# Cross-attention with routed experts: score matmuls on four column tiles, block transposes on VectorE, and one step pipeline over all batch pairs

## The chip, the cores and the metric

The kernel runs on one core of a Trainium2 chip. Its engines are TensorE (PE: matmuls, with weight loads that may run beside them), VectorE (DVE), ScalarE (ACT), GpSimd (POOL) and SyncE (SP, which here only issues DMAs). Each engine works through its own list of instructions in order; semaphores tie the lists together. The metric is the time of one execution in microseconds of device time. What is computed stays the same.

## What is computed

Eight batches of 100 tokens attend, with 16 heads, to 1444 context rows each; then a gated mixture of 64 experts follows.

```python
def _L0_xattn_ref(inputs_q, inputs_kv, Wq, Wk, Wv, Wo):      # (8,100,256), (8,1444,256)
    q = (inputs_q @ Wq).reshape(b, sq, H, HD) * (1.0 / np.sqrt(HD))     # H = 16, HD = 128
    k = (inputs_kv @ Wk).reshape(b, skv, H, HD)
    v = (inputs_kv @ Wv).reshape(b, skv, H, HD)
    scores = jnp.einsum('bqhd,bkhd->bhqk', q, k)
    attn = jax.nn.softmax(scores, axis=-1)
    ctx = jnp.einsum('bhqk,bkhd->bqhd', attn, v).reshape(b, sq, H * HD)
    return ctx @ Wo
...
x = x + jnp.tanh(g_xattn[0]) * _L0_xattn_ref(_layernorm(x), ctx_2048, Wq, Wk, Wv, Wo)
x = x + jnp.tanh(g_ffn[0]) * _L0_ffn_ref(_layernorm(x), gate_w, w_gate, w_up, w_down, sh_gate, sh_up, sh_down)
```

`_L0_ffn_ref` picks 6 of 64 experts per token, scatters the tokens' rows to the experts (up to 150 each), applies a SwiGLU of width 176 to each and adds the results back, beside one shared SwiGLU.

## The kernel before

**Algebra and precision.** Wq and Wk are folded to M = Wq Wk' per head, Wv and Wo to N = Wv Wo, so that the queries (`q`, 256 long) meet the context itself. Every matmul of the attention is made of three: the f32 operands are split into a high half (f16) and a low half (bf16), and high x high, high x low and low x high are added in PSUM (`products`, L1059). A high half comes from a copy, on ScalarE for what lies in PSUM (`high`, L635), and a low half from a subtraction, on VectorE (`low`, L801).

**Tiles and steps.** A batch has 16 x 100 = 1600 queries: 12 tiles of 128 and one of 64 (`TILES` = 13). Two batches form a pair; a pair runs through `STEPS` = 26 steps, one tile each, and three more steps that only finish. There are four pairs: the first and the last are written out, the two between are a loop. In step s:
- TensorE makes the scores of tile s: 128 queries against 1444 keys, in three PSUM banks, 12 matmuls of 512 columns and 6 of 420 (L1201). It signals `s_twobanks` and `s_scores`.
- VectorE takes the maxima in two pieces (L927, L932, L934), ScalarE the exponential of the whole row in one instruction with its sum (L687), VectorE scales by the inverse sum (L941).
- One step later TensorE transposes the tile's probabilities in 12 blocks of 121 keys (`t_fill`, L1154, instruction L1164), four to a bank; ScalarE and VectorE split each bank into `pt_hi` and `pt_lo` (fills "T").
- Two tiles (once three) form a group; when its probabilities are transposed TensorE adds up probabilities times context in two or three pieces (`weighted_sum`, L1168; which step, `PV`), 72 matmuls per group, which ScalarE and VectorE split to `ut_hi` and `ut_lo`.
- In steps 16 and 28 of a pair (`Y_STEP`) 96 matmuls apply N to all heads of a batch. Routing (`route`, stages 0 to 11) follows in the next steps.
- "q" fills (12 matmuls of 200 columns) make the queries of two heads, "N" fills in the first pair the matrices N. All fills go through two PSUM banks (`stage`), and `take(n)` waits until the one before last has been emptied.

**Other queues.** SP loads the context in 10 pieces per batch through two buffers `raw`; GpSimd splits each piece (`split`, L516) into `ct_hi`, `ct_lo` (keys along the free axis) and `c_hi`, `c_lo` (121 keys on the partitions, `KC` = 12 chunks), scales a routed batch and sends its rows to the experts' table in HBM with six indirect DMAs (`dispatch`, L557). After the context of batch 1 SP also issues five DMAs that write zeros over the experts' table and two sums in HBM (L425 to L431), the first of 9.6 MB. A routing waits for them with `s_zero`, for the first time at step 16. Behind the attention stand the shared and the routed experts, which no part of the change touches.

Of the kernel before, what the change touches and what calls it, by code (L numbers as in the profile page):

```python
# [85 lines left out]
Q_AFTER = {n: AHEAD + n for n in range(H // 2 - AHEAD)}  # L86
AHEAD_EARLY = {27: [(1, 1)]}
AHEAD_LATE = {25: [(0, 0)], 26: [(0, 1), (1, 0)], 28: [(2, 0), (2, 1)]}
TBANKS = KC // 4


def t_fills(s):

    return [("T", s - 1, k) for k in range(TBANKS)] if 1 <= s <= STEPS else []


def q_fills(s):
    return [("q", Q_AFTER[s], c) for c in range(DC)] if s in Q_AFTER else []


def ahead_fills(s, late):
    return [("ahead", hp, c) for hp, c in (AHEAD_LATE if late else AHEAD_EARLY).get(s, [])]
# [8 lines left out]
N_AT = {3 + n // 2: [n - n % 2, n - n % 2 + 1] for n in range(H)}


def n_fills(s, first):
    return [("N", h, 0) for h in N_AT.get(s, [])] if first else []


FIRST_FILL = {}
for _s in range(STEPS + 3):
    for _f in t_fills(_s) + q_fills(_s) + n_fills(_s, True) + ahead_fills(_s, False) + ahead_fills(_s, True):  # L120
        FIRST_FILL[_f] = len(FIRST_FILL)
assert len(FIRST_FILL) == FILLS + H and H % 2 == 0

LAST_FILL = {}
for _s in range(STEPS + 3):
    for _f in t_fills(_s) + q_fills(_s):
        LAST_FILL[_f] = len(LAST_FILL)
assert FILLS % 2 == 0 and FILLS == H // 2 * DC + TBANKS * STEPS

# [1259 lines left out]
```

## Time and profile before

| | |
|---|---|
| median of three runs | 1465.06 us (1455.3 to 1469.01) |
| the profiled execution | 1468.43 us; span from first to last instruction 1466.5 us |
| TensorE matmuls | 1401.7 us busy (96% of the span), 10336 |
| VectorE | 817.5 us (56%) |
| ScalarE | 573.2 us (39%) |
| GpSimd | 426.5 us (29%) |
| chain that ended last | TensorE 86%, VectorE 4%, DMA 3%, issue 3%, ScalarE 2% |
| mean granted clock of TensorE | 0.979 of 2.4 GHz |

Busy time says how long an engine had an instruction in work. Matmuls are pipelined, so a row's duration is longer than its distance to the next row's start; rates are read from the starts. The chain is followed back from the last instruction to what released it. "[12.3 <-X]" behind a row is idle time before it and what ended it. SPq and ACTq are DMA issues of these engines; their duration is the time for which the issuing queue was held.

### The profile page before, as it was taken

What the parts mean: (1) busy time and instruction counts of PE and PEld (TensorE: products, weight loads), DVE (VectorE), ACT (ScalarE), POOL (GpSimd) and SP (SyncE); (2) the same over time, 40 slices, a digit from 0 to 9 for tenths busy, and PEclk for the clock granted to TensorE, in tenths of its full rate; (3) what the DMA queues carried; (4) which work ended last, traced back from release to release, by engine and by line L of the source; (5) the groups of instructions that cost most, each with busy time, mean ns of one, the idle gap of its engine ahead of it and who ended that gap; (6) DMA issues with size and microseconds to landing.
All of it is one profiled execution on the core that took longest, in us unless ns stands there. A gap on an engine that the chain in (4) does not pass through costs nothing.

```text
span 1466.5 us, 28089 instructions
## 1 busy us (share of the span) xinstructions
PE 1401.7 (96%) x10336; PEld 1021.8 (70%) x10432; DVE 817.5 (56%) x1660; ACT 573.2 (39%) x1140; POOL 426.5 (29%) x389
## 2 busy tenths in 40 slices
PE   7999999999999999999999999999999899999992
PEld 5677677786776877677677786776876666656651
DVE  6666646637676465466746737665465334455441
ACT  4444423424343233243324324343242326666661
POOL 4620006014101410150105014001111117777783
PEclk9999999999999999999999999999999969999996
DMA  7599402001100110030002001100000528999984
GB/s 238 163 255 96 82 1 85 6 23 52 39 2 22 52 40 5 22 87 1 23 4 87 1 26 56 42 1 22 20 7 18 162 61 200 231 229 229 217 194 90
DMA packets 123317, 116.96 MB, mean 80 GB/s; under 512 B 40829, under 2 KB 109113, under 8 KB 123209
## 3 DMA queue, kind: packets, MB, share of 16 engines
q1 hardware_dynamic: 106633, 97.91, 26.4%
q0 software_dynamic: 15696, 16.74, 6.7%
q8 instruction: 75, 1.23, 0.4%
q10 hardware_dynamic: 880, 0.82, 0.2%
q14 instruction: 33, 0.27, 0.1%
HBM read 82.79 MB, written 32.62 MB: 79 GB/s over the span
## 4 chain that ended last, share of the span: by engine, by line
PE 86%; DVE 4%; DMA 3%; issue 3%; ACT 2%; SPq 1%; POOLq 0%; DVEq 0%; POOL 0%; ACTq 0%
PE ps L1063 63%; PE ps L1164 9%; PE ps L1324 5%; PE ps L1323 4%; PE ps L1299 2%; ACT probs L687 2%; PE ps L1269 1%; DMA moe_sum<-eo,xe 1%; PE ps L1148 1%; DVE part_max L927 1%; DVE pt_lo L804 1%; DMA x<-x_rows 1%; DMA w_raw<-in_wk_t 1%; DVE q_lo L804 1%; PE ps L1088 0%
## 5 line engine op out<-in xcount | busy, mean ns | idle before, releaser
L638 ACT ACTIVATE pt_hi<-ps 121x512 f16<-121x512 f32 (+1 forms) x312 | 170.8, 579 | 521.1 <-PE ps L1164 520.8
L1063 PE MATMUL ps<-pt_hi,c_hi 121*128 121x256 f16 (+1 forms) x1152 | 320.1, 278 | 1.6 <-DVE ut_lo L951 1.6
L1063 PE MATMUL ps<-pt_hi,c_lo 121*128 121x256 f16 (+1 forms) x1152 | 319.5, 277 | 0.0
L1063 PE MATMUL ps<-pt_lo,c_hi 121*128 121x256 bf16 (+1 forms) x1152 | 319.4, 277 | 0.0
L1063 PE MATMUL ps<-ct_hi,q_hi 128*128 128x512 f16 (+3 forms) x624 | 229.6, 368 | 7.5 <-ACT probs L687 4.2
L1063 PE MATMUL ps<-ct_hi,q_lo 128*128 128x512 f16 (+3 forms) x624 | 228.6, 366 | 5.3 <-issue 0.2
L804 DVE TENSOR_TENSOR pt_lo<-ps,pt_hi 121x512 bf16<-121x512 f32 (+1 forms) x312 | 198.9, 664 | 60.4 <-ACT pt_hi L638 58.9
L616 POOL DMA_INDIRECT moe_sum<-eo,xe x128 | 190.4, 1487 | 82.8 <-issue 42.6
L927 DVE TENSOR_REDUCE part_max<-ps 128x1 f32<-128x1024 f32 (+1 forms) x104 | 127.2, 1223 | 133.2 <-PE ps L1063 131.7
L1063 PE MATMUL ps<-ct_lo,q_hi 128*128 128x512 bf16 (+2 forms) x528 | 192.3, 364 | 0.0
L562 POOL DMA_INDIRECT xn_rows<-row,scat_u x48 | 48.3, 1006 | 469.7 <-DVE scat_u L902 400.2
L1164 PEld LDWEIGHTS ps<-ident,probs 128*121 128x121 f32 (+1 forms) x1248 | 157.9, 183 | 28.5 <-issue 8.2
L1164 PE MATMUL ps<-ident,probs 128*121 128x128 f32 (+1 forms) x1248 | 172.6, 274 | 1.9 <-DVE pt_lo L804 1.7
L687 ACT ACTIVATE probs<-ps,neg_max 128x1444 f32<-128x1444 f32 (+1 forms) x104 | 151.7, 1459 | 53.9 <-DVE neg_max L934 53.6
L1063 PEld LDWEIGHTS ps<-pt_hi,c_hi 121*128 121x128 f16 x1152 | 112.5, 98 | 27.7 <-issue 2.7
L1063 PEld LDWEIGHTS ps<-pt_lo,c_hi 121*128 121x128 f16 x1152 | 113.0, 98 | 23.5
L1063 PEld LDWEIGHTS ps<-pt_hi,c_lo 121*128 121x128 bf16 x1152 | 112.6, 98 | 19.0
L941 DVE TENSOR_SCALAR probs<-probs,row_inv 128x1444 f32<-128x1444 f32 (+1 forms) x104 | 107.8, 1036 | 3.7
L1063 PEld LDWEIGHTS ps<-ct_hi,q_lo 128*128 128x128 bf16 (+1 forms) x624 | 61.3, 98 | 66.0 <-issue 0.5
L1063 PEld LDWEIGHTS ps<-ct_hi,q_hi 128*128 128x128 f16 (+1 forms) x624 | 61.6, 99 | 60.8 <-issue 6.5
L549 POOL TENSOR_TENSOR rstd<-std,minus_half 100x1 f32<-100x1 f32 x8 | 4.5, 567 | 337.0 <-DVE std L851 337.0
L979 DVE TENSOR_TENSOR xet_lo<-ps,xet_hi 128x300 bf16<-128x300 f32 x64 | 30.1, 471 | 117.2 <-ACT xet_hi L724 111.5
(160 smaller groups left out, 2325.9 us busy)
## 6 DMA issues: line engine op xcount, KB each, us to landing
wgu<-in_egu_t SPq DMA_DIRECT2D x64, 352.0 KB
raw<-in_ctx_cols SPq DMA_DIRECT2D x32, 361.0 KB
raw<-in_ctx_rows SPq DMA_DIRECT2D x40, 242.0 KB
xe<-xn_rows SPq DMA_DIRECT2D x64, 150.6 KB
xn_rows<-row SPq DMA_DIRECT2D x1, 9600.0 KB
wd<-in_ed_t SPq DMA_DIRECT2D x64, 88.0 KB
wd<-in_ed_t SPq DMA_DIRECT2D x64, 64.0 KB
xn_rows<-row SPq DMA_DIRECT2D x1, 2400.0 KB
```

The costliest lines, as they stand in the source:

```text
L562: nc.gpsimd.indirect_dma_start(xn_rows[:, :], bass.IndirectOffsetOnAxis(ap=scat_u[0:S, j, k:k + 1], axis=0), row[0:S, j], None).then_inc(s ...
L616: nc.gpsimd.indirect_dma_start(moe_sum[k % 2][:, :], bass.IndirectOffsetOnAxis(ap=xe[:, k, h, D:D + 1].bitcast(U32), axis=0), eo[:, k % NO ...
L638: nc.scalar.activation(dst, src, ACT.Copy, scale=scale).then_inc(s_hi, 1)
L687: nc.scalar.activation(probs[0:m, s % 2, 0:KV], scores[0:m, 0:KV], ACT.Exp, bias=neg_max[0:m, s % 2:s % 2 + 1], scale=1.0, accum_out=row_s ...
L804: nc.vector.tensor_tensor(dst, src, hi, ALU.subtract).then_inc(s_free, 1)
L927: nc.vector.tensor_reduce(part_max[0:m, 0:1], scores[0:m, 0:1024], AX.X, ALU.max, negate=True).then_inc(s_part, 1)
L941: nc.vector.tensor_scalar(probs[0:m, s % 2, 0:KV], probs[0:m, s % 2, 0:KV], row_inv[0:m, col], PSCALE, ALU.mult, ALU.mult).then_inc(s_norm, 1)
L979: nc.vector.tensor_tensor(xet_lo[:, k2], stage[:, k2, 0:DC * CAP].rearrange("p (c t) -> p c t", c=DC), xet_hi[:, k2], ALU.subtract).then_i ...
L1063: ins = nc.tensor.matmul(dst, l, r, start=first and n == 0, stop=last and n == len(steps) - 1)
L1164: ins = nc.tensor.transpose(stage[0:KP, bank, c * 128:c * 128 + m], probs[0:m, t % 2, (4 * k + c) * KP:(4 * k + c + 1) * KP], ident[0:m, 0:m])
L1323: nc.tensor.matmul(dst[:, h * D:(h + 1) * D], hid[:, k2, 0, slots], wd[:, k, 0], start=True, stop=False)
L1324: ins = nc.tensor.matmul(dst[:, h * D:(h + 1) * D], hid[0:FB, k2, 1, slots], wd[0:FB, k, 1], start=False, stop=True)
```

## The change

**Keys on four column tiles.** The 1444 keys are cut into four quarters of 361. A query tile is cut into subtiles of 32 (`QB`, `SUBS`). For one subtile each of the six matmuls becomes four, one for each quarter, with 32 columns of weights placed at column 0, 32, 64 or 96 of the array (`tile_position`), whose results lie on partitions 0 to 31, 32 to 63, and so on. A subtile takes one PSUM bank, four banks hold a tile, and subtile k of the next tile waits only for exponential k of this one. `pt` has chunks of 32 keys of each quarter, 12 chunks of 4 x 32.

**Transposes on VectorE.** The 12 transposes on TensorE and their split go. VectorE transposes 32 x 32 blocks of all probabilities of a tile in one instruction from `probs` to `pt` (`turn_over`), ScalarE makes `pt_hi` of it (`probs_high`), GpSimd `pt_lo` (`probs_low`). There is one `pt`; the transpose of the next tile waits for `probs_low` of this one (`s_plo`).

**Softmax across partitions.** A row's maximum and sum now lie on four partition groups. VectorE reduces per quarter, combines by two small operations and copies the result to the four groups (`largest`), likewise the sums (`sums`); scaling by the inverse sum moves to ScalarE (`normalise`, four instructions).

**One pipeline.** The three finishing steps of a pair are gone but for the last: weighted sums, projection and routing that belong behind step 25 are done in steps 0 to 15 of the next pair (`events_at`). q fills for the next pair lie in steps 14 to 25; all fills use one bank. Context is loaded in 14 smaller pieces and split one or two a step (`PIECE_AT`).

**Zeros.** The five DMAs of zeros move from SP to ScalarE's queue, into step 2 of the first pair (`zero_tables`).

```diff
-KC = 12
-KP = -(-KV // KC)
+QB = 32
+KG = 128 // QB
+KQ = KV // KG
+KC = -(-KQ // QB)
...
+            def zero_tables():
+
+                sc.wait_ge(s_z, 2)
+                groups = xn_rows[0:DUMP].rearrange("(p r) d -> p r d", p=128)
+                sc.dma_start(groups[:, :, 0:D], row[:, 0:1, 0:D].to_broadcast([128, SP_, D])).then_inc(s_zero, 16)
+                sc.dma_start(groups[:, :, D + 1:RW], row[:, 0:1, 0:E].to_broadcast([128, SP_, E])).then_inc(s_zero, 16)
...
+            def normalise(i, s):
+
+                sc.wait_ge(s_inv, i * STEPS + s + 1)
+                m = tile_subs(s)
+                for k in range(m):
+                    ins = nc.scalar.activation(probs[:, k, 0:KQ], probs[:, k, 0:KQ], ACT.Copy, scale=row_inv[:, k:k + 1])
+                ins.then_inc(s_norm, 1)
...
+                sc.wait_ge(s_turn, i * STEPS + s + 1)
...
+                nc.scalar.activation(pt_hi[g % 2][:, :, off:off + m], pt[:, :, 0:m], ACT.Copy).then_inc(s_phi, 1)
...
+                pool.wait_ge(s_phi, i * STEPS + s + 1)
+                pool.sem_inc(s_seen, 1)
+                nc.gpsimd.tensor_tensor(pt_lo[g % 2][:, :, off:off + m], pt[:, :, 0:m], pt_hi[g % 2][:, :, off:off + m], ALU.subtract).then_inc(s_plo, 1)
...
+            def turn_over(i, s):
+
+                m = tile_subs(s)
+                dve.wait_ge(s_norm, i * STEPS + s + 1)
+                if not (isinstance(i, int) and i == 0 and s == 0):
+                    dve.wait_ge(s_plo, i * STEPS + s)
+                nc.vector.transpose(pt[:, :, 0:m * QB].rearrange("p b (k q) -> p k b q", q=QB),
+                                    probs[:, 0:m, :].rearrange("p k (b q) -> p k b q", q=QB)).then_inc(s_turn, 1)
...
+                    for n, (l, r) in enumerate(steps):
+                        for g in range(KG):
+                            ins = nc.tensor.matmul(scores[g * QB:(g + 1) * QB, k], l, r[:, g, 0:KQ], start=n == 0, stop=n == len(steps) - 1,
+                                                   tile_position=(0, g * QB))
...
-                    for c in range(4):
-                        ins = nc.tensor.transpose(stage[0:KP, bank, c * 128:c * 128 + m],
-                                                  probs[0:m, t % 2, (4 * k + c) * KP:(4 * k + c + 1) * KP], ident[0:m, 0:m])
...
+                            if s > 0 and k < tile_subs(s - 1):
+                                pe.wait_ge(s_exp, i * (STEPS * SUBS - SUBS) + subs_before(s - 1) + k + 1)
```

On TensorE, in a middle step of the first pair, the kernel before has the last score matmuls of a tile, transposes of the tile before between them, then the weighted sum:

```order
L1063 MATMUL ps<-ct_hi,q_lo 128x512
L1063 MATMUL ps<-ct_hi,q_hi 128x512
L1063 MATMUL ps<-ct_lo,q_hi 128x512
L1063 MATMUL ps<-ct_hi,q_lo 128x512
L1164 MATMUL ps<-ident,probs 121x128 [waits s_free,s_norm]
L1164 MATMUL ps<-ident,probs 121x128 x3
L1164 MATMUL ps<-ident,probs 121x128 [waits s_free]
L1164 MATMUL ps<-ident,probs 121x128 x3
L1063 MATMUL ps<-ct_hi,q_hi 128x420
L1063 MATMUL ps<-ct_lo,q_hi 128x420
L1063 MATMUL ps<-ct_hi,q_lo 128x420
L1063 MATMUL ps<-ct_hi,q_hi 128x420
```

In the changed kernel the last two thirds of a subtile's score matmuls stand directly before an N fill and the weighted sum (x4: one for each quarter):

```order
L1278 MATMUL ps<-ct_hi,q_hi 32x361 [waits s_exp]
L1278 MATMUL ps<-ct_hi,q_hi 32x361 x3
L1278 MATMUL ps<-ct_lo,q_hi 32x361 x4
L1278 MATMUL ps<-ct_hi,q_lo 32x361 x4
L1278 MATMUL ps<-ct_hi,q_hi 32x361 x4
L1278 MATMUL ps<-ct_lo,q_hi 32x361 x4
L1278 MATMUL ps<-ct_hi,q_lo 32x361 x4
L1264 MATMUL ps<-n_lo,n_hi 128x256 [waits s_free,s_wn]
```

The transposes have gone from TensorE, and a wait on the exponential stands ahead of each subtile instead of each tile.

On VectorE a whole step of the kernel before reads, from the first maximum to the N fills:

```order
L927 TENSOR_REDUCE part_max<-ps 128x1 [waits s_twobanks]
L804 TENSOR_TENSOR pt_lo<-ps,pt_hi 121x4x128 [waits s_hi] x2
L932 TENSOR_REDUCE part_max<-ps 128x1 [waits s_scores]
L934 TENSOR_TENSOR neg_max<-part_max 128x1 [waits s_part]
L804 TENSOR_TENSOR pt_lo<-ps,pt_hi 121x4x128 [waits s_hi]
L939 RECIPROCAL row_inv<-row_sum 128x1 [waits s_exp]
L941 TENSOR_SCALAR probs<-probs,row_inv 128x1444 [waits s_inv]
```

and a whole step of the changed one, with the transpose of the tile before behind the two reductions:

```order
L1044 TENSOR_REDUCE part_max<-ps 128x2 [waits s_scores] x2
L1028 STREAM_TRANSPOSE pt<-probs 128x4x12x32 [waits s_plo,s_norm]
L1000 TENSOR_TENSOR two_max<-part_max 64x4 [waits s_part]
L1002 TENSOR_TENSOR neg_max<-two_max 32x4 [waits s_two]
L1005 COPY neg_max<-neg_max 32x4 [waits s_quad]
L1005 COPY neg_max<-neg_max 32x4 x2
L1012 TENSOR_TENSOR two_sum<-part_sum 64x4 [waits s_exp]
L1014 TENSOR_TENSOR row_sum<-two_sum 32x4 [waits s_tsum]
L1016 RECIPROCAL row_sum<-row_sum 32x4 [waits s_qsum]
L1019 TENSOR_SCALAR row_inv<-row_sum 32x4 [waits s_rec]
L1019 TENSOR_SCALAR row_inv<-row_sum 32x4 x3
```

`pt_lo` has moved from VectorE to GpSimd, and the scaling of `probs` to ScalarE; the maxima of a tile stand behind the transpose of the tile before, which waits for GpSimd (`s_plo`) and ScalarE (`s_norm`).

On SP's queue the kernel before issues the zeros between the last pieces of batch 1's context and the first loads of the routing:

```order
L402 DMA raw<-in_ctx_rows 121x256 [waits s_split]
L403 DMA raw<-in_ctx_rows 113x256
L425 DMA xn_rows<-row 9600x1x256 [waits s_z]
L426 DMA xn_rows<-row 9600x1x64
L427 DMA xn_rows<-hotpos 9600x1x1
L430 DMA moe_sum<-row 950x1x256 x2
L432 DMA gate_w<-in_gate_t 128x2x64
```

In the changed kernel they stand on ScalarE's, at the end of step 2 and ahead of step 3:

```order
L770 ACTIVATE probs,part_sum<-ps,neg_max 128x361 [waits s_turn,s_max]
L770 ACTIVATE probs,part_sum<-ps,neg_max 128x361 x3
L690 ACTIVATE q_hi<-ps 128x2x200 [waits s_full]
L746 ACTIVATE pt_hi<-pt 128x12x128 [waits s_turn]
L722 DMA xn_rows<-row 9600x1x256 [waits s_z]
L723 DMA xn_rows<-row 9600x1x64
L724 DMA xn_rows<-hotpos 9600x1x1
L727 DMA moe_sum<-row 950x1x256 x2
L735 ACTIVATE probs<-probs,row_inv 128x361 [waits s_inv]
L735 ACTIVATE probs<-probs,row_inv 128x361 x3
L690 ACTIVATE q_hi<-ps 128x2x200 [waits s_full]
L770 ACTIVATE probs,part_sum<-ps,neg_max 128x361 [waits s_turn,s_max]
```

The five DMAs are now followed, on the same queue, by the scaling of tile 2 and the exponential of tile 3.

## Rows read from the trace of the kernel before

**Rows 1.** Busy time of each engine, first to last exponential (x instructions).
```profile
core 0: us, PE busy (x) PEld busy (x) DVE busy (x) ACT busy (x) POOL busy (x), PEclk, DMA share, GB/s
46.70:1115.70 1069.00, 1052.50 (x7820) 794.86 (x7913) 641.79 (x1207) 392.74 (x702) 203.20 (x220) 1.00 0.19 43
```

**Rows 2.** Timeline of TensorE in one step (start us, us, engine line op out<-in xcount).
```profile
402.57 0.38 PE L1063 MATMUL ps<-ct_hi,q_lo 128*128 128x512 f16 x1
402.78 1.03 PE L1164 MATMUL ps<-ident,probs 128*121 128x128 f32 x8
403.65 0.34 PE L1063 MATMUL ps<-ct_hi,q_hi 128*128 128x420 f16 x1
...
404.72 0.27 PE L1063 MATMUL ps<-pt_hi,c_hi 121*128 121x256 f16 x1
404.83 0.27 PE L1063 MATMUL ps<-pt_lo,c_hi 121*128 121x256 bf16 x1
```

**Rows 3.** Chain that ended last, in order of time (start us, us, what).
```profile
379.27 3.50 PE ps L1063 x31
388.17 3.50 PE ps L1063 x31
```

**Rows 4.** Timeline of TensorE, down matmuls of the experts.
```profile
1201.61 0.66 PE L1323 MATMUL ps<-wd,hid 112*75 112x256 f32 x2
1202.19 0.65 PE L1324 MATMUL ps<-wd,hid 64*75 64x256 f32 x2
```

**Rows 5.** Timeline of TensorE, the two small matmuls of a routing.
```profile
298.41 0.19 PE L1134 MATMUL ps<-seen,ones 100*100 100x64 bf16 x1
298.44 0.21 PE L1135 MATMUL ps<-mask,tri 100*100 100x64 bf16 x1
```

**Rows 6.** Timeline of ScalarE in one step.
```profile
403.42 1.08 ACT L638 ACTIVATE pt_hi<-ps 121x512 f16<-121x512 f32 x2 [4.26 <-PE ps L1164]
...
406.51 1.46 ACT L687 ACTIVATE probs<-ps,neg_max 128x1444 f32<-128x1444 f32 x1
407.85 0.20 ACT L687 ACTIVATION_READ_ACCUMULATOR probs<-ps,neg_max 128x1 f32 x1
```

**Rows 7.** Groups of GpSimd by line and shape (busy us, mean ns | idle before).
```profile
L562 POOL DMA_INDIRECT xn_rows<-row,scat_u x48 | 48.3, 1006 | 469.7 <-DVE scat_u L902 400.2 <-issue 68.9 <-DMA xn_rows<-row,scat_u 0.6
...
L600 POOL TENSOR_TENSOR sgu_lo<-sgu,sgu_hi 128x1408 bf16<-128x1408 f32 x1 | 2.9, 2857 | 0.1
```

**Rows 8.** Timeline of VectorE at two places.
```profile
61.88 0.75 DVE L934 TENSOR_TENSOR neg_max<-part_max 128x1 f32<-128x1 f32 x1
...
399.38 0.97 DVE L941 TENSOR_SCALAR probs<-probs,row_inv 128x1444 f32<-128x1444 f32 x1
400.27 0.16 DVE L864 RECIPROCAL esum<-esum 100x1 f32<-100x1 f32 x1
400.58 0.25 DVE L865 TENSOR_SCALAR ex<-ex,esum 100x64 f32<-100x64 f32 x1
```

**Rows 9.** Groups of VectorE by line and shape, the two reductions.
```profile
L927 DVE TENSOR_REDUCE part_max<-ps 128x1 f32<-128x1024 f32 x96 | 117.5, 1224 | 129.0 <-PE ps L1063 128.0
...
L932 DVE TENSOR_REDUCE part_max<-ps 128x1 f32<-128x420 f32 x96 | 56.2, 585 | 0.3 <-PE ps L1063 0.3
```

**Rows 10.** Timeline of GpSimd at the first place of rows 8.
```profile
61.05 1.56 POOL L538 TENSOR_TENSOR ct_lo<-raw,ct_hi 128x722 bf16<-128x722 f32 x1
```

**Rows 11.** Timeline of SP's queue, issues of the tables' zeros.
```profile
77.05 1.13 SPq L425 DMA_DIRECT2D xn_rows<-row  x1
78.22 33.63 SPq L426 DMA_DIRECT2D xn_rows<-row  x1
111.89 29.36 SPq L427 DMA_DIRECT2D xn_rows<-hotpos  x1
141.29 17.04 SPq L430 DMA_DIRECT2D moe_sum<-row  x2
```

**Rows 12.** Line 704, ScalarE's stores (duration ns min/median/max, first and last start).
```profile
L704 ACTq DMA_DIRECT2D x_rows<-x_pair x8: 293/302/611, 219.3 to 1147.3; - x8
```

More of the change, by code:

```diff
@@ L85, with fills_at @@
 AHEAD = 3
[L86 to L102, printed above, removed]
+FIRST_Q = {n: AHEAD + n for n in range(H // 2 - AHEAD)}
+NEXT_Q = {14: 0, 16: 1, 18: 2, 19: 3, 21: 4, 22: 5, 24: 6, 25: 7}
+N_AT = {5 + n // 2: [n - n % 2, n - n % 2 + 1] for n in range(H)}
+def fills_at(s, first, last):
+    out = []
+    if first and s in FIRST_Q:
+        out += [("q", FIRST_Q[s], c) for c in range(DC)]
+    if first:
+        out += [("N", h, 0) for h in N_AT.get(s, [])]
+    if not last and s in NEXT_Q:
+        out += [("next", NEXT_Q[s], c) for c in range(DC)]
+    assert len(out) <= 2
+    return out
+FIRST_FILL = {}
 FILL = {}
-for _s in range(STEPS + 3):
-    for _f in t_fills(_s) + q_fills(_s) + ahead_fills(_s, False) + ahead_fills(_s, True):
+for _s in range(STEPS):
+    for _f in fills_at(_s, True, False):
+        FIRST_FILL[_f] = len(FIRST_FILL)
+    for _f in fills_at(_s, False, False):
         FILL[_f] = len(FILL)
 FILLS = len(FILL)
[L111 to L128, printed above, removed]
+assert FILLS == H // 2 * DC and len(FIRST_FILL) % 2 == 0
 PV = {}
@@ L152, in links_before, with routing_at @@
     return sum(n for at, n in LINKS.items() if at < stage)
-def routing_at(step, first):
+def routing_at(a, drain):
     out = []
     for j, start in ROUTE_AT.items():
-        if 0 <= step - start < ROUTE_STAGES and not (j == 1 and first):
-            out.append((-1 if j == 1 else 0, step - start))
+        if 0 <= a - start < ROUTE_STAGES and not (j == 1 and drain):
+            out.append((j, a - start))
     return out
@@ L681, in pair @@
-                for s in range(ALL_STEPS):
-                    for f in t_fills(s):
+                        high(n, n_hi[:, f[1]].rearrange("p c d -> p (c d)"), fill_bank)
+                    else:
+                        q_high(n, f[1], f[2])
+                for s in range(ALL_STEPS if last else STEPS):
+                    fills = fills_at(s, first, last) if s < STEPS else []
+                    if s == 0 and not first:
+                        normalise(i - 1, STEPS - 1)
+                    elif 0 < s <= STEPS:
+                        normalise(i, s - 1)
+                    for f in fills[0:1]:
@@ new lines, in pair @@
+                for s in range(ALL_STEPS if last else STEPS):
+                    fills = fills_at(s, first, last) if s < STEPS else []
+                    if s < STEPS:
+                        for h in range(tile_subs(s) // 2):
+                            dve.wait_ge(s_scores, i * 2 * HALVES + halves_before(s) + h + 1)
+                            nc.vector.tensor_reduce(part_max[:, 2 * h:2 * h + 2], scores[:, 2 * h:2 * h + 2], AX.X, ALU.max, negate=True).then_inc(s_part, 1)
+                    if s == 0 and not first:
+                        turn_over(i - 1, STEPS - 1)
+                    elif 0 < s <= STEPS:
+                        turn_over(i, s - 1)
+                    if s < STEPS:
+                        largest(i, s)
+                    for f in fills[0:1]:
```

565 lines of the change are left out of this document (301 added, 264 removed).

## The prediction

> **What bounds the kernel now.** I read the sum over the attention stretch first, from the first exponential (46.7 us) to the last (1115.7 us). In these 1069.0 us TensorE is busy for 1052.5 at granted clock 1.00; VectorE has 641, ScalarE 394, GpSimd 203 [rows 1]. Then the timeline of one step: a matmul of 512 columns is followed 0.21 us later, one of 256 columns 0.11 later, and 8 of the 12 transposes of a tile's probabilities occupy 402.78 to 403.65, 0.109 each [rows 2]. That is 0.0042 us per ten columns and 0.0025 per matmul (my fit): 361 columns 0.153, 200 columns 0.086. Scores 3.7 (12 of 512, 6 of 420), transposes 12 x 0.109 = 1.3, weighted sum 3.9 (36 of 256): 8.9 us. The chain that ended last, in order of time, shows steps 8.90 apart and TensorE's line in them [rows 3]: its own work is the period.
>
> **What TensorE loses and gains.** Transposes go: 96 x 1.3 + 8 x 0.7 = 131 us. The eight half tiles cost half the keys' stream instead of all of it: 8 x 1.8 = 15 us. Added: two changes of the array's shape per step. No tiled score exists in the trace; the nearest change of shape is between the down matmuls of 112 and 64 rows, where two passes of 256 f32 columns (twice the 0.107 of 256 f16 columns each, 0.43) repeat every 0.58 us, so 0.15 to 0.16 us stand still at each [rows 4]; 208 changes, 33 us. Net 113 us less.
> The streams: a group of four 32-column matmuls, if the four run at once, takes 0.153 us (2400 groups, 367 us, as now); if they queue, 0.61. Issue is no bar: two small matmuls start 0.03 us apart with a weight load between [rows 5], so eight instructions can fit in 0.15. No row shows whether four tiles stream together. I take 0.153 to 0.23; below 0.23 it changes nothing, as follows.
>
> **The new circle.** What was TensorE's now passes through all engines, and with one buffer `pt` it closes on itself: exp(s), then on ScalarE `probs_high`(s-1), GpSimd `probs_low`(s-1), VectorE's transpose of tile s (which waits for `probs_low`(s-1)), the maxima of s+1 queued behind that transpose, exp(s+1). One turn per step:
> - exp: ScalarE takes 0.60 for 512 columns (a second one 0.49 later) and 1.46 for 1444, 0.92 ns a column [rows 6]. Four of 361 with a read of the accumulator (0.10 of its slot): 4 x 0.43 + 0.2 = 1.9.
> - `ut_hi`, queued between, in 12 of 26 steps 0.6: 0.3. A q copy in 8 of 26: 0.1.
> - `probs_high`, 1536 columns: 0.60 + 1024 x 0.92 ns = 1.5.
> - `probs_low`: the same form on GpSimd with 1408 columns took 2.86 [rows 7]; 1536: 3.1.
> - block transpose of 1536 f32 columns: not in the trace. Below: the scaling of 1444 columns, 0.97 [rows 8], so 1.0. A reduction takes 1.22 for 1024 and 0.58 for 420 [rows 9]: at that rate 1.7. Above: half that rate, should filling and emptying a block not overlap, 3.3. I take 1.7, the slower of the two VectorE rates that the trace has.
> - maxima across quarters: two linked operations and three small copies. Linked small operations start 0.31 apart [rows 8]: 0.6 + 0.5 = 1.1.
> - four hand-overs between engines of about 0.1: 0.4. Waits for GpSimd's port (next paragraph), 0.3 on average.
> Sum: 10.4 us a step, against 8.9 now. Scores of s+1 start when the first exponential of s has ended, 1.4 before the last, and last 3.7, with reductions 0.9 behind; the transpose starts 4.9 after. So scores up to 5.4 us a tile (0.23 a group) are hidden.
>
> Where VectorE reads two operands while GpSimd works it can be held: small operations of one column take 0.16, but the minimum at 61.88 took 0.75 [rows 8], when GpSimd's `ct_lo` ran from 61.05 to 62.61 [rows 10]. The new kernel has four such operations per step, and seven small copies and scalings, just before or behind GpSimd's 3.1 us. The Trainium skill ("SBUF — State Buffer", section Who interferes with whom) says that a VectorE instruction with two SBUF inputs and a GpSimd instruction reading SBUF exclude each other for the whole instruction; by that rule a sum that starts after `probs_low` waits up to 3.1 us. The 0.75 agrees. My margin: the sums need 0.9 + 4 x 0.17 = 1.6 after exp, and `probs_low` starts 1.6 after it. Too close to call; it is a rival.
>
> **The queue that is moved.** `zero_tables` takes five DMAs from SP to ScalarE's queue, in step 2 of the first pair, ahead of `normalise`(2) and exp(3). On SP they held the queue from 77.05 to 158.37: 1.1, 33.6, 29.4 and 17.0 us for the two last [rows 11]. The second waits while the first's 9.6 MB go out. SP had nothing urgent behind it; now behind them stand every later exponential and high half, and for these wait VectorE, GpSimd and TensorE. ScalarE's slack there is 2 (its `normalise` ends 1.5 after `probs_high`, the transpose starts 3.2 after). Cost 81.3 - 2 = 79 us, plus 2 (my estimate: some us at 1.2 GHz) for TensorE's clock after the pause. Lower bound of this cost: nothing, if ScalarE's queue takes descriptors freely; upper: 83.
>
> **The sum.** Per pair 24 steps of 10.4 = 249.6. A half tile saves half of exp, transpose, high and low (4.1), twice: -8.2. Two steps carry the head projection, 96 matmuls of 0.11 = 10.5 us on TensorE: from the end of scores(s) TensorE runs 3.9 + 10.5 + 3.7, then reduction, transpose, maxima, exp and hand-overs 5.9 make 24.0, and exp(s) ended 8.1 after its scores: 15.9 each, 31.8. Two dispatches of six indirect DMAs of 1.0 busy [rows 7], 7.5 with gaps, plus a split of 1.5, exceed GpSimd's free 7.3 by some 2: +4. Pair: 277.2; four: 1108.8. Less 5.5 (the first pair has one projection inside) and 10 (one interval fewer than steps): 1093, against 1069 now: +24. The drain behind the last exponential is TensorE's last sums and projection, as now. The expert part is not touched.
> 1466.5 + 24 + 79 + 2 = 1571.5; the span shown is 1.4 us above the median of the three runs (the whole execution, 1468.4, is 3.4 above it, and lies 1.9 above its span), so 1570.
> Each 0.1 us in the circle is worth 22 x 4 x 0.1 = 8.8 us.
> Splits in smaller pieces (14 for 10, row pieces as four DMAs) cost nothing: a piece needs 1.4 to 1.9 us of GpSimd's 7.3, and SP has 10 us a step; without that cover it would be added to the circle, 1.5 a step. The moved fills cost nothing since TensorE has 1.5 to 2 us to spare per step.
>
> **Rivals.**
> - *ScalarE's queue is not held* (its own ring swallows all five). For it: ScalarE's eight stores of today take 0.3 us each [rows 12]; against: they are 0.1 MB each, and SP's first of 9.6 MB took 1.1 too, only the next one waited. 1570 - 81 = 1489. Range 1430 to 1530, since the circle at 10.1 or less then makes it equal or faster. 14%.
> - *The circle is longer*: the transpose at half rate (+1.6) or sums caught behind `probs_low` (reductions 1.8 and `normalise` come after it, +1.7): 12.1 us a step, 1570 + 150 = 1720. 15%.
> - *The column tiles don't stream together.* Two at a time, the 367 us of scores double and TensorE is the bound again: 1466.5 - 113 + 367 + 81 = 1800; all in turn, three times 367 more, 2535. It decides from 0.23 us a group. 12%. The Trainium skill ("TensorE: Matmul & The Clock Gate", section Part 3: Packing small matmuls) states 2.38 times for three column tiles, and that weight loads overlap running matmuls only where the row group differs; the first would by my estimate give 0.19 a group, hidden; the second speaks for this rival. No row decides.
> - *The other side: TensorE stays the bound and all that it sheds is gained.* Mechanism: the circle turns in less than TensorE's step, which happens only if transpose, maxima and hand-overs together stay 1.2 below my values, decided at a circle of 9.2. Even with ScalarE held: 1466.5 - 113 + 81 = 1435. 4%.
>
> **How the numbers follow.** Forecast 55% (1530 to 1610 alone), the others 14, 15, 12, 4. The range 1480 to 1740 leaves out the fast side of the first rival and the last one (about 10%) and nearly all of the third. Faster than 1% below (about what a measurement can tell from no change): 4 + 4 = 8%; within 1%: 4%; slower: 88%.
>
> **What would show it.** ScalarE's DMA rows in step 2 with durations of tens of us and a TensorE pause of about 75 us near 75 to 155. Steps 10.4 apart, with TensorE waiting for ScalarE's exponential some 1.5 to 2 us in each, and VectorE's transpose waiting for GpSimd. `probs_low` at 3.1, transpose at 1.7. Groups of four score matmuls 0.15 to 0.2 apart. Wrong if TensorE shows no such waits, if the transpose takes 3, or if ScalarE passes its DMAs in some us.

## The result and the profile after

The changed kernel takes 1605.0 us (median of four runs, 1590.4 to 1606.8) beside 1465.0 for the kernel before on the same chip: a ratio of 1.096, 95% interval 1.089 to 1.103. The forecast was 1570 in a range of 1480 to 1740. The profiled execution has a span of 1605.1 us, 138.6 more than before, where 105 were forecast. An execution over 1.5% above the fastest of its kernel is left out of medians and ratios; among the kernels below only e8 has one. I compare spans stretch by stretch:

| stretch | before | after | more | forecast |
|---|---|---|---|---|
| start to first exponential | 46.7 | 48.0 | 1.3 | 0 |
| first to last exponential | 1069.0 | 1202.5 | 133.5 | 105 |
| last exponential to last matmul of the head projection | 30.7 | 33.9 | 3.2 | 0 |
| rest (routing, experts) | 320.0 | 320.7 | 0.7 | 0 |

The page of the kernel after, part 1 and the chain that ended last by engine and by line:
```profile
PE 1316.9 (82%) x16912; PEld 960.9 (60%) x16912; DVE 881.6 (55%) x2380; ACT 806.8 (50%) x1924; POOL 748.5 (47%) x557
...
PE 33%; ACT 17%; DVE 14%; POOL 12%; issue 11%; DMA 7%; ACTq 5%; SPq 1%; POOLq 0%; DVEq 0%
```
TensorE held 86% of the chain before and holds 33% now; ScalarE has gone from 2% to 17, VectorE from 4 to 14, GpSimd from 0 to 12. Busy time from the first to the last exponential (columns as in [rows 1]):
```profile
47.98:1250.45 1202.47, 970.86 (x14338) 734.55 (x14338) 706.23 (x1920) 623.02 (x1482) 508.71 (x378) 0.93 0.20 41
```
TensorE sheds 82 us of work and still the stretch is 133 longer: no engine is full, which is what a circle looks like in this view. One plain step in the chain, in order of time, from the exponential of one tile to that of the next:
```profile
501.44 1.09 ACT probs L770 x4
502.52 1.38 ACT pt_hi L746
...
504.08 3.11 POOL pt_lo L584
...
507.28 0.10 DVE pt L1028
507.38 1.71 issue
509.09 0.17 DVE two_max L1000
...
509.82 0.17 DVE neg_max L1005
...
510.02 0.06 ACT probs L770
```
This exponential began at 500.24, the next at 510.02: 9.78 us, and no TensorE row between them. (Of the transpose's 1.78 the chain shows 0.10 under its name and the rest as "issue".) It answers to [rows 3], where TensorE's line stood in every step of 8.90. What waits for what, in total:
```profile
POOL pt_lo L584 <- ACT pt_hi L746: 667.3, 98, 84.4
ACT probs L770 <- DVE neg_max L1005: 403.1, 104, 10.6
...
DVE pt L1028 <- POOL pt_lo L584: 100.1, 68, 3.3
PE ps L1278 <- ACT probs L770: 92.7, 58, 3.9
```
The last row is TensorE waiting for exponentials, 58 times.

The zeros, in ScalarE's timeline (they answer to [rows 11]):
```profile
73.63 0.69 ACTq L722 DMA_DIRECT2D xn_rows<-row  x1
...
74.36 30.88 ACTq L723 DMA_DIRECT2D xn_rows<-row  x1
105.27 27.57 ACTq L724 DMA_DIRECT2D xn_rows<-hotpos  x1
132.87 22.00 ACTq L727 DMA_DIRECT2D moe_sum<-row  x2
154.92 1.57 ACT L735 ACTIVATE probs<-probs,row_inv 128x361 f32<-128x361 f32 x3 [79.42 <-issue]
```
The queue is held from 73.63 to 154.9, and this one step takes 89.0 us.

The column tiles, in TensorE's timeline (they answer to [rows 2]):
```profile
434.32 0.33 PE L1278 MATMUL ps<-ct_hi,q_lo 128*32 128x361 f16 x4
434.47 0.33 PE L1278 MATMUL ps<-ct_hi,q_hi 128*32 128x361 f16 x4
434.63 0.33 PE L1278 MATMUL ps<-ct_lo,q_hi 128*32 128x361 bf16 x4
```
Four matmuls of 361 columns, their four weight loads with them, every 0.153 us: all four tiles stream together.

### The profile page after: what moved, and what is told of

Same layout as the page of the kernel before. It is cut to its first block, busy times and chain, and to the rows that moved or that the text cites. A ratio compares the mean times of both kernels' runs of the same rounds, so it can differ in the third digit from the quotient of the medians.

```text
span 1605.1 us, 43648 instructions
## 1 busy us (share of the span) xinstructions
PE 1316.9 (82%) x16912; PEld 960.9 (60%) x16912; DVE 881.6 (55%) x2380; ACT 806.8 (50%) x1924; POOL 748.5 (47%) x557
## 4 chain that ended last, share of the span: by engine, by line
PE 33%; ACT 17%; DVE 14%; POOL 12%; issue 11%; DMA 7%; ACTq 5%; SPq 1%; POOLq 0%; DVEq 0%
PE ps L1180 15%; PE ps L1278 12%; POOL pt_lo L584 11%; ACT probs L770 9%; DVE pt L1028 5%; ACT pt_hi L746 5%; DMA moe_sum<-eo,xe 5%; DVE neg_max L1005 3%; PE ps L1421 2%; PE ps L1420 2%; ACTq L723 2%; ACTq L724 2%; ACTq L727 1%; PE ps L1366 1%; ACT ut_hi L778 1%
## 5 line engine op out<-in xcount | busy, mean ns | idle before, releaser
L584 POOL TENSOR_TENSOR pt_lo<-pt,pt_hi 128x1536 bf16<-128x1536 f32 (+1 forms) x104 | 311.5, 2995 | 667.3 <-ACT pt_hi L746 667.3
L770 ACT ACTIVATE probs<-ps,neg_max 128x361 f32<-128x361 f32 x400 | 219.5, 562 | 403.1 <-DVE neg_max L1005 403.1
L1278 PE MATMUL ps<-ct_hi,q_hi 128*32 128x361 f16 x3200 | 279.9, 338 | 99.5 <-ACT probs L770 92.7
L1180 PE MATMUL ps<-pt_hi,c_hi 128*128 128x256 f16 (+1 forms) x1152 | 320.6, 278 | 13.6 <-DVE ut_lo L1066 13.4
L1180 PE MATMUL ps<-pt_lo,c_hi 128*128 128x256 bf16 (+1 forms) x1152 | 319.9, 278 | 0.0
L1180 PE MATMUL ps<-pt_hi,c_lo 128*128 128x256 f16 (+1 forms) x1152 | 319.8, 278 | 0.0
L735 ACT ACTIVATE probs<-probs,row_inv 128x361 f32<-128x361 f32 x400 | 207.2, 607 | 145.0 <-issue 80.3
L1278 PE MATMUL ps<-ct_lo,q_hi 128*32 128x361 bf16 x3200 | 279.0, 337 | 0.0
L1278 PE MATMUL ps<-ct_hi,q_lo 128*32 128x361 f16 x3200 | 277.9, 336 | 0.0
L1028 DVE STREAM_TRANSPOSE pt<-probs 128x1536 f32<-128x1536 f32 (+1 forms) x104 | 178.3, 1715 | 179.7 <-POOL pt_lo L584 100.1
```

Of the source, the lines that this page charges most:

```text
L584: nc.gpsimd.tensor_tensor(pt_lo[g % 2][:, :, off:off + m], pt[:, :, 0:m], pt_hi[g % 2][:, :, off:off + m], ALU.subtract).then_inc(s_plo, 1)
L735: ins = nc.scalar.activation(probs[:, k, 0:KQ], probs[:, k, 0:KQ], ACT.Copy, scale=row_inv[:, k:k + 1])
L770: nc.scalar.activation(probs[:, k, 0:KQ], scores[:, k], ACT.Exp, bias=neg_max[:, k:k + 1], scale=1.0, accum_out=part_sum[:, k:k + 1]).then ...
L1028: nc.vector.transpose(pt[:, :, 0:m * QB].rearrange("p b (k q) -> p k b q", q=QB), probs[:, 0:m, :].rearrange("p k (b q) -> p k b q", q=QB) ...
L1180: ins = nc.tensor.matmul(dst, l, r, start=first and n == 0, stop=last and n == len(steps) - 1)
L1278: ins = nc.tensor.matmul(scores[g * QB:(g + 1) * QB, k], l, r[:, g, 0:KQ], start=n == 0, stop=n == len(steps) - 1, tile_position=(0, g * QB))
```

## The experiments

The first removes the pause, so that the pipeline can be judged alone; the others start from it, but for e4, which starts from the kernel before. The experiments ran in three groups on other chips, and each ratio is to the kernel before in its own group: 1454.7 us beside e1 to e4, 1466.1 beside e5 to e8, 1466.5 beside e9 to e12. The stretch from first to last exponential, read from one profiled execution each, is the cleanest measure; e1 and e12, the same kernel in two groups, are 2 us apart in it. "Caught" is how much longer than 0.16 us VectorE's small operations on maxima and sums lasted, in total; what catches them is told below.

| kernel | median us | ratio to before (95%) | first to last exponential | caught |
|---|---|---|---|---|
| before | 1465 | 1 | 1069.0 | |
| after | 1605.0 | 1.089 to 1.103 | 1202.5 | 30 |
| e1 zeros in pieces | 1520.4 | 1.038 to 1.053 | 1121.6 | 29 |
| e12 the same again | 1513.7 | 1.030 to 1.040 | 1123.6 | |
| e2 two `pt` | 1477.7 | 1.007 to 1.021 | 1077.8 | 59 |
| e3 halves | 1526.7 | 1.043 to 1.054 | 1132.9 | 108 |
| e4 before, zeros on ScalarE | 1549.4 | 1.058 to 1.068 | 1149.3 | |
| e5 maxima first | 1559.2 | 1.058 to 1.073 | 1168.1 | 159 |
| e6 maxima first, PSUM | 1460.2 | 0.992 to 1.001 | 1055.8 | 0 |
| e7 e6 in halves | 1454.9 | 0.990 to 0.998 | 1052.4 | 3 |
| e8 e6, two `pt` | 1444.8 | 0.972 to 0.993 | 1044.5 | 2 |
| e9 low half twice | 1795.8 | 1.218 to 1.236 | 1384.2 | 29 |
| e10 sums in PSUM | 1510.1 | 1.028 to 1.037 | 1106.3 | 15 |
| e11 four products | 1563.7 | 1.060 to 1.075 | 1168.0 | 28 |

**e1: the zeros off ScalarE's queue, in pieces.** On SP, one of 13 pieces behind each context piece of batch 1.
```diff
-                    if first and s == 2:
-                        zero_tables()
...
-            context(1)
+            for k in range(PIECES):
+                context(1, [k])
+                zero_piece(k)
```


> The changed kernel with the zeros of the tables back on SP's queue, in 13 pieces, one behind each context piece of the second batch, so that no piece holds the queue for more than some 8 us. Theory (ScalarE's queue held for 81.3 us costs one step of 89.0 instead of 10): 1605 - 79 = 1526 us, and the interval of steps 2 to 3 of the first pair is 10 to 11 us. Rival (the transfers themselves, or TensorE's clock after the pause, cost most of it): over 1560. Rival (SP held instead, so that GpSimd waits for context pieces): steps 3 to 14 of the first pair at 12 or more, 1545 or more.

The stretch is 80.9 us shorter and the step of 89.0 is one of 10.8. So the pause costs 81 us, and what is left of the increase, 52.6, is the pipeline's. None of the 13 issues held SP for long: the longest, one of the two sums, and the 9600 rows of 4 bytes:
```profile
68.58 1.12 SPq L447 DMA_DIRECT2D xn_rows<-row  x1
...
157.65 0.96 SPq L452 DMA_DIRECT2D moe_sum<-row  x1
...
178.70 0.65 SPq L454 DMA_DIRECT2D xn_rows<-hotpos  x1
```
The last two are not cut: they are whole DMAs of the five. On ScalarE's queue, right behind the others, the 4-byte rows held it for 27.6 us and the two sums for 22.0; here they take 0.65, and 0.96 and 0.79. So it is the distance between the DMAs, and not their number of rows alone, that keeps the queue free. (The context issues behind the first two pieces took 5.9 and 4.7 us; how much of that is due to the zeros I did not separate.)

**e4: only the move of the queue.** The kernel before with `zero_tables` in the same place of ScalarE's list.
```diff
-            sp.dma_start(groups[:, :, 0:D], row[:, 0:1, 0:D].to_broadcast([128, SP_, D])).then_inc(s_zero, 16)
...
+                    if first and s == 2:
+                        zero_tables()
```


> The kernel before, with nothing but the five zero transfers moved from SP's queue to ScalarE's, at the end of step 2 of the first pair. Theory (the queue is held until the transfers' descriptors are taken, and exponentials stand behind): one step of some 88 us instead of 8.9, 1465 + 79 + 2 = 1546 us. Rival (in this kernel ScalarE is idle over half the time, so part is hidden): 1465 to 1500.

1549 us, the stretch 80.3 longer than before, one step of 88.9. The half-idle ScalarE hides almost nothing of the 81, since the next exponential stands behind the DMAs in its list. The medians are 94.8 apart, 14 more than the stretches; up to 12 of them can come from behind the attention (last section), which the edit does not touch.

**e9 and e11: is the circle the limit, and is TensorE not?** e9 works the low half out twice on GpSimd; e11 gives TensorE a third more score matmuls.
```diff
+                nc.gpsimd.tensor_tensor(pt_lo[g % 2][:, :, off:off + m], pt[:, :, 0:m], pt_hi[g % 2][:, :, off:off + m], ALU.subtract).then_inc(s_once, 1)
+                pool.wait_ge(s_once, i * STEPS + s + 1)
```


> The first experiment with GpSimd's low half worked out twice per tile, one after the other, 3.1 us more in full tiles and 1.6 in half ones. Theory (the low half stands whole in the circle, so 0.1 us in it is 8.8 us): 96 x 3.1 + 8 x 1.6 = 310 us, plus some for small operations caught by the longer busy GpSimd: 1520 + 310 = 1830 us, up to 1870. Rival (TensorE or ScalarE is the limit in many steps, the low half is partly hidden): 1650 to 1780.

```diff
-for l, r in ((lh, rh), (lh, rl), (ll, rh))]
+for l, r in ((lh, rh), (lh, rl), (ll, rh), (ll, rl))]
```


> The first experiment with a fourth product of the splits (low of q by low of context) in the scores: 32 groups of four column-tile matmuls instead of 24 per tile, 1.2 us more of TensorE per step, 4.9 instead of 3.7. Theory (the forecast's cover: scores up to 5.4 us a tile lie beside the circle): no change in ordinary steps, 0 to 15 us in all from the steps with the head projection (each has scores in its chain: 8 x 1.2 = 10) and from steps at the lower clock: 1530 us. Rival (TensorE is the limit after all): 100 x 1.2 = 120 us more, 1640.

e9: 261 us more than e12 in the stretch. (The medians are 282 apart; in the profiled executions 13 of the difference lie behind the attention and 5 in the drain.) Plain steps go from 9.8 and 10.3 to 13.0 and 13.5, the whole of the instruction; only steps with the head projection (16.1 to 15.4) and those behind a half tile (10.3 to 9.9) hide it, 31 and 13 us of the 49 that are missing from 310. e11: plain steps stay 9.8 and 10.3 to the tenth, with TensorE now busy in nearly all of such a step (columns as in [rows 1]):
```profile
423.00:433.00 10.00, 9.67 (x184) 7.38 (x176) 5.50 (x15) 6.03 (x17) 5.16 (x4) 1.00 0.11 31
```
What e11 adds to the stretch, 44 us rather than 0 to 15, lies elsewhere: the seven steps with the projection take 2.9 more each (19.0 for 16.1), the step of a half tile 11.2 instead of 9.0, and the first pair 17 us in all. So the cover holds in plain steps and is thinner than I thought where TensorE has other work.

**e2: two buffers for the transposed tile.**
```diff
+        pt = [sb(attn, f"pt{n}", [128, KC, 128]) for n in range(2)]
...
-                if not (isinstance(i, int) and i == 0 and s == 0):
-                    dve.wait_ge(s_plo, i * STEPS + s)
+                if not (isinstance(i, int) and i == 0 and s < 2):
+                    dve.wait_ge(s_plo, i * STEPS + s - 1)
```


> The first experiment with two buffers for the transposed tile, used in turn; the transpose of a tile waits for the low half of the tile before the last. To make room the low halves of the last six head matrices take the places of the first six, so these products use wrong low halves. Theory (the circle closes through the single buffer): the steps get shorter. What is left is a second circle: exponential 2.2, high half of the tile before 1.5, normalise 2.05, transpose 1.8, maxima 0.9, hand-overs 0.4, ut_hi and q copies 0.4 = 9.2 us, against some 10.1: 88 x 0.9 = 79 us less, 1447 us (1420 to 1480). Rival (TensorE's own 8.4 us is all that is left): near 1400. Rival (the single buffer is not what sets the step, but TensorE or ScalarE): 1526 again.

1477.7 us, the stretch 43.8 shorter: the single buffer does close the circle, but of the 79 expected 35 are missing. The column "caught" has risen by 30, from 29 to 59 us, and the seven projection steps take 17.5 to 18.3 us instead of 16.0 to 16.7; how much of either is lost time this run alone does not show, as an operation can be caught beside the circle. What "caught" is shows in one place of e1, VectorE and then GpSimd at the same time:
```profile
580.80 0.50 DVE L1006 TENSOR_TENSOR two_max<-part_max 64x4 f32<-64x4 f32 x1
581.34 0.15 DVE L1008 TENSOR_TENSOR neg_max<-two_max 32x4 f32<-32x4 f32 x1
581.52 1.38 DVE L1011 COPY neg_max<-neg_max 32x4 f32<-32x4 f32 x3
```
```profile
580.68 0.61 POOL L590 TENSOR_SCALAR c_hi<-raw 128x512 f16<-128x512 f32 x1
581.38 1.15 POOL L594 TENSOR_TENSOR c_lo<-raw,c_hi 128x512 bf16<-128x512 f32 x1
```
The minimum of 0.16 us ends at 581.30 with GpSimd's `c_hi` (581.29), the first copy at 582.55 with `c_lo` (582.53). The transpose beside the two instructions before them takes its usual 1.78.

**e3: one buffer, handed over in halves.** Transpose, high and low half each in two instructions of 64 queries, each waiting for its half.
```diff
-                nc.vector.transpose(pt[:, :, 0:m * QB].rearrange("p b (k q) -> p k b q", q=QB),
-                                    probs[:, 0:m, :].rearrange("p k (b q) -> p k b q", q=QB)).then_inc(s_turn, 1)
+                for h in range(m // 2):
...
+                    nc.vector.transpose(pt[:, :, 2 * h * QB:(2 * h + 2) * QB].rearrange("p b (k q) -> p k b q", q=QB),
+                                        probs[:, 2 * h:2 * h + 2, :].rearrange("p k (b q) -> p k b q", q=QB)).then_inc(s_turn, 1)
```


> The first experiment with one buffer, but transpose, high half and low half done in two halves of 64 queries each, handed on by the half. Theory (one circle through ScalarE, GpSimd, VectorE): exponential 2.2, first high half 0.9, two low halves 1.6 each, second transposed half 0.9, maxima 0.9, hand-overs 0.5 = 8.6 us, so the circle of the second experiment, 9.2 plus 0.2 for more instructions, takes its place: 1526 - 88 x 0.7 = 1465 us. Rival (fixed cost of GpSimd's and VectorE's smaller instructions eats the gain): 1500 to 1530.

No gain, 11 us more in the stretch. The low half now starts half a high half earlier, before the sums are done. The scalings of the inverse sums of full tiles, in e1 and in e3 (busy us, mean ns):
```profile
L1025 DVE TENSOR_SCALAR row_inv<-row_sum 32x4 f32<-32x4 f32 x384 | 75.4, 196 | 7.3
```
```profile
L1031 DVE TENSOR_SCALAR row_inv<-row_sum 32x4 f32<-32x4 f32 x384 | 142.1, 370 | 7.2
```
75 of them, of either tile size, are caught for 1.25 us on average, and outside the projection nearly all steps with 2.9 us of it take 11.4 or more, most others 9.2 to 10.4. That was a correlation still, so the next runs test it.

**e5: the maxima into VectorE's idle time, caught on purpose.** In e1 VectorE stands idle between its second reduction and the transpose.
```diff
                     if s < STEPS:
+                        largest(i, s)
+                    if s == 0 and not first:
...
-                    if s < STEPS:
-                        largest(i, s)
```


> The first experiment with one change of order on VectorE: the maxima across quarters of tile s+1 stand ahead of the transpose of tile s. In the first experiment VectorE stands idle for 1.5 us there, until GpSimd's low half is done. Theory (a VectorE instruction with two SBUF inputs does not start or end while GpSimd's instruction runs): the first minimum is caught until the low half ends, its duration rises from 0.16 to 1 us or more in nearly all steps, the chain of minima and copies still stands in the circle, and the time stays 1520 us within 15. Rival (no such exclusion, the few long ones have another cause): the maxima leave the circle, 0.95 us a step, 1520 - 84 = 1436 us.

Slower still: 46 us more in the stretch. VectorE and GpSimd in one step:
```profile
452.03 1.47 DVE L1006 TENSOR_TENSOR two_max<-part_max 64x4 f32<-64x4 f32 x1
453.54 0.54 DVE L1008 TENSOR_TENSOR neg_max<-two_max 32x4 f32<-32x4 f32 x1
454.11 1.39 DVE L1011 COPY neg_max<-neg_max 32x4 f32<-32x4 f32 x3
```
```profile
450.38 3.10 POOL L604 TENSOR_TENSOR pt_lo<-pt,pt_hi 128x1536 bf16<-128x1536 f32 x1 [7.19 <-ACT pt_hi L754]
453.45 0.61 POOL L590 TENSOR_SCALAR c_hi<-raw 128x512 f16<-128x512 f32 x1
454.15 1.15 POOL L594 TENSOR_TENSOR c_lo<-raw,c_hi 128x512 bf16<-128x512 f32 x1
```
The first minimum ends with the low half (453.50 and 453.48), the second with `c_hi` (454.08 and 454.06), and the first copy with `c_lo` (455.33 and 455.30). I had counted only the first as caught; the links behind it are caught by the split: 159 us in all, 130 more than in e1, of which 46 lengthen the stretch, where I expected no change.

**e6: the same order, no two SBUF inputs in the maxima.** Maxima, partial maxima and row sums in free columns of the scores' banks. (The first addition of the sums keeps its two SBUF inputs.)
```diff
+        part_max, two_max, four_max = (ps[:, 0, KSTRIDE + SUBS * n:KSTRIDE + SUBS * (n + 1)] for n in range(3))
+        row_sum = ps[:, 3, KSTRIDE:KSTRIDE + SUBS]
...
+                nc.vector.tensor_copy(upper[0:64, 0, 0:m], part_max[64:128, 0:m]).then_inc(s_half, 1)
```


> The same order, and the small operands of the maxima (and the row sums) in free columns of the PSUM banks of the scores, so that no small operation in the steps' maxima has two SBUF inputs; three more small operations a step. Theory (exclusion by the port): no minimum or copy is caught, the maxima (now 1.5 us) fit into VectorE's idle time, the circle is exponential 2.2, high half 1.5, low half 3.1, transpose 1.8, hand-overs 0.3 and half a ut_hi = 9.1, 84 us less, and part of the 28 us of caught operations comes back: 1425 us (1405 to 1450), below the kernel before. Rival (the circle is not what sets the step): 1500 or more.

From 1559 to 1460 us with three more operations per step: the stretch is 112 us shorter than e5's and 13 shorter than the kernel before's. None of 416 copies is caught:
```profile
L1016 DVE COPY neg_max<-ps 32x4 f32<-32x4 f32 (+1 forms) x416 | 63.1, 152 | 7.8
```
Against the 1425 forecast, plain steps take 9.1 and 9.5, as expected, but the steps with the projection rise to 18. That is 12 of the 29 us by which the stretch misses its 95 less than e1; the others I did not break down.

**e7 and e8: halves, and two buffers, without the catching.** The diffs are those of e3 and e2 on top of e6.

> The same, with transpose, high half and low half handed on in halves of 64 queries, as in the third experiment. There the scaling of the row sums took 1.25 us instead of 0.16 in 75 steps, caught by the low half that starts earlier; here it reads PSUM. Theory (exclusion ate the gain of the halves): the circle is 2.2 + 0.9 + 1.6 + 1.6 + 0.95 + 0.2 = 7.5 us, the second circle (exponential, high halves, normalise, transpose) 8.2, so TensorE's 8.4 is the step: 1425 - 50 = 1375 to 1400 us. Rival (halves themselves cost more): as the run before or slower, 1425 to 1450.

> The run with maxima first and PSUM operands, with the two buffers for the transposed tile of the second experiment (the low halves of six head matrices are again wrong). Theory: neither circle reaches TensorE's step of 8.4 us any more (exponential 2.2, ut_hi 0.3, high half 1.5, normalise 2.05, transpose 1.8, hand-overs 0.3 = 8.1), so this is TensorE's bound and gives its size: 1370 to 1395 us. Rival (a third limit, such as ScalarE's order or GpSimd's pieces): 1420 or more.

Both miss their numbers: 3 and 11 us less in the stretch than e6, not 50. The chain of one step of e8:
```profile
400.83 0.66 ACT probs L779 x2
...
401.53 4.05 PE ps L1289 x96
...
405.61 0.93 DVE ps L1055
...
408.01 1.79 DVE pt L1039
```
With the maxima ahead of the transpose a third circle closes through the scores: first exponential 0.7, scores 4.05, reduction 0.93, maxima 1.45, transpose 1.79, with the gaps 9.06 us from 400.83 to the next exponential at 409.89. I had left it out. e7's chain has the same step (9.04 us from 399.99). No run takes this third circle away, so that it is the limit is read from the chain and not tested. e7, which computes everything, is the fastest full version, 0.2 to 1.0% below the kernel before.

**e10: the step behind a half tile.** e1 with only the row sums in PSUM.
```diff
+        row_sum = ps[:, 3, KSTRIDE:KSTRIDE + SUBS]
...
+                                pe.wait_ge(s_inv, i * STEPS + s)
```


> The first experiment with the row sums (and nothing else) in free columns of a PSUM bank, so that the reciprocal and the four scalings do not read SBUF; TensorE writes the last quarter of the next scores only when these are done. Theory (in the step behind a half tile the high half takes 0.85 us instead of 1.5, so the low half starts before the scalings are done and catches one for 1.6 us, which takes back what the half tile saves): the step behind a half tile falls from 10.3 to about 8.5 us, seven times, and some others by less: 12 to 18 us less, 1503 us beside 1520. Rival (the caught scalings are covered by GpSimd's low half anyway): 1515 to 1525.

In e1 and after, the step behind a half tile is no shorter than others. The kernel after, VectorE and GpSimd:
```profile
415.95 2.16 DVE L1019 TENSOR_SCALAR row_inv<-row_sum 32x4 f32<-32x4 f32 x4
418.14 1.73 DVE L1044 TENSOR_REDUCE part_max<-ps 128x2 f32<-128x722 f32 x2
```
```profile
416.25 1.65 POOL L584 TENSOR_TENSOR pt_lo<-pt,pt_hi 128x768 bf16<-128x768 f32 x1 [6.23 <-ACT pt_hi L746]
```
Four scalings that take 0.68 us in all elsewhere take 2.16, until just behind the end of the low half. In e10 that place reads
```profile
469.97 0.65 DVE L1025 TENSOR_SCALAR row_inv<-ps 32x4 f32<-32x4 f32 x4
```
and the step behind falls from 10.3 (9.9 at a pair's start) to 8.4 in all pairs, seven times, 12.0 us together. The stretch falls by 17.3 beside e12: the last steps of the pairs give 5.7 more, the half tiles' own steps take 2.4 back. The medians differ by 3.6 only (1510.1, where 1503 was expected). In the profiled executions the difference lies behind the attention, where e10 takes 13 us more (last section).

## Why the forecast was right in kind and 34 us short

- **What bounds the kernel, and that TensorE's gain is not cashed: right.** e11 shows it: a third more score matmuls leave plain steps alone, and e9 shows the other side. (ScalarE's busy time is 392.7 us in [rows 1], not 394; nothing hangs on it.)
- **The queue, 79 us and 2 for the clock: right as a sum.** 80.9 (after against e1), 80.3 (e4 against before); the 2 for the clock are in them and were not measured by themselves.
- **The column tiles, 0.153 to 0.23: right at the lower end.** The Trainium skill ("TensorE: Matmul & The Clock Gate", section Part 3: Packing small matmuls) lets weight loads overlap only where the row group differs, which spoke for the rival. Here the four tiles share all rows, and their groups are 0.153 us apart with the loads of 0.10 us hidden: the trace does not agree.
- **The circle, 10.4 a step: nearly right in plain steps** (9.8, and 10.3 with `ut_hi`). High half 1.5, low half 3.1, transpose 1.78 for 1.7, exponentials 2.16 for 1.9, maxima 0.9 for 1.1. The slower of VectorE's two rates was the right choice for the transpose. Across steps 1 to 11 this is 0.3 a step less than forecast.
- **"A half tile saves half of exp, transpose, high and low (4.1), twice: -8.2": the step that failed.** In e1's second pair the two intervals around the middle half tile are 8.8 and 10.3, against 2 x 10.05: 1.0 saved, and around the last one nothing. In its place stands this: the high half is 0.85 instead of 1.5, so the low half starts before the scalings are done, and catches them. That is my rival "sums caught behind `probs_low`", which I took for all steps or none: in full tiles the scalings are done 0.25 us before the low half starts (424.94 and 425.19 in one step of e1), and in half ones that margin is gone. Against the forecast 2.4 us are missing around the middle half tile of this pair and 4.6 around the last, some 25 over all pairs. e10 shows the cause for 12 of them (the steps behind), and its stretch is 17.3 shorter in all; the rest stays open.
- **"A q copy in 8 of 26: 0.1" and "port waits 0.3 on average": the sum held, the place did not.** The 30 us caught are 0.3 a step over 104, but 12 of them sit behind half tiles and 10 in steps 22 to 24 with two row pieces. In step 22 `ut_hi`, a q copy, routing's exponential and 1.2 us of catching come together: 11.9 us. Steps 14 to 24 of the second pair average 10.85 outside the projection, 4.5 us more than forecast.
- **Projection steps: 16.1 and 16.6 for 15.9 twice. Dispatch, +4: not seen.** Its indirect DMAs lie in steps 3 and 4, 16 and 17; the plain ones among them, 3 and 16, are at most 0.6 us longer than their like.
- **Not foreseen:** the loop's return in the middle of the attention, 17.1 us instead of 11.4 for that step (the kernel before pays for its return too, 40.8 against 36.9 us from the last exponential of a pair to the next pair's first, so only some 2 of these 5.7 are new); and a slower first pair. The waits of the circle also lower TensorE's clock, to a mean of 0.96 over e1's stretch beside 1.00 in [rows 1], in many short pieces; what that costs I did not break down. Per pair, e1 against the forecast: 285.0 for 271.7, 288.6 and 283.8 for 277.2, 263.9 for 267.2: 28 us together, which is the 52.6 measured less the 24 forecast. That it is no more is in part luck: in the second pair 2.7 us that plain steps were forecast too long and the 4 of dispatch cancel the 7 of the half tiles. The drain's 3.2 is new too: TensorE's last group of sums starts 10.6 us behind the last exponential and not 7.6, since high half, low half, transpose and a part of the routing on VectorE now stand between; one projection follows in both kernels.

For the lock the Trainium skill ("SBUF — State Buffer", section Who interferes with whom) says more than I used: copies and `tensor_scalar` in their two-port modes are excluded as well as operations with two SBUF inputs, reductions never, and for the whole instruction. By that rule the trace agrees in every row above: minima, copies and scalings end with GpSimd's instruction or just behind it, and the reductions keep their time beside it (two in 1.92 us in e1, at 424.97, with the low half from 425.19 to 428.30).

## What to carry to other kernels

When work leaves the full engine, look for the ring that the single buffer closes through all engines, and add it up for every kind of step, short tiles too: a short tile changes the phase of the engines, not only their load. Where VectorE and GpSimd alternate in such a ring, small operations with two SBUF inputs, copies and scalings are worth keeping in PSUM or away from GpSimd's long instructions; here, with the same order of the steps, this decided between 1559 and 1460 us. Large DMAs issued one right behind the other belong on a queue with nothing urgent behind them, or spread over steps.

## What the runs showed beyond that

- **Distance frees the queue.** The same zeros held a queue for 81.3 us as five DMAs back to back, and for 0.4 to 1.1 us each as 13, 6 to 11 us apart, three of which are whole DMAs of the five.
- **The clock behind the attention has two outcomes.** The matmuls of the shared experts that follow the routing take 23 or 12 us, at a granted clock of 0.50 or 1.00 (1.2 or 2.4 GHz), after a wait for the rows `x`. The windows of e10 and of e12 (columns as in [rows 1]):
```profile
1215.70:1238.40 22.70, 22.11 (x58) 15.06 (x59) 6.32 (x14) 0.42 (x2) 0.32 (x1) 0.50 0.28 65
```
```profile
1230.00:1242.00 12.00, 11.24 (x57) 8.38 (x58) 6.40 (x15) 0.42 (x1) 1.60 (x2) 1.00 0.52 125
```
  In the profiled executions of before, after, e2 and e7 to e11 everything behind the attention takes 318 to 321 us, in those of e1, e3, e4, e5, e6 and e12 307 to 309. So two medians can differ by up to 12 us, about 1%, for a reason that the edit does not touch. Which outcome the executions without a profile had is not seen. What decides it I did not test; the length of TensorE's wait alone does not, as it is 2.3 to 3.9 us in the eight executions at 0.50 and 1.8 to 3.1 in the six at 1.00.
- **At the loop's return three things meet.** In e1 TensorE first waits 3.6 us for `q_lo`, until 606.39, and in this wait its granted clock falls to 0.50 (1.2 GHz): the q matmuls behind it start 0.167 us apart instead of 0.09. Then, at the return, the chain has 4.0 us in which TensorE waits for nothing that the trace shows. The clock stays at 0.50 until 618.8, so the scores of that tile take 6.0 instead of 3.7 us. The kernel before stands still for 2.0 us there. The window from 609 has a mean clock of 0.65:
```profile
609.00:623.00 14.00, 9.17 (x122) 5.99 (x122) 4.07 (x9) 2.70 (x5) 3.09 (x1) 0.65 0.02 6
```
